# Attention step of a transformer block on one core: value products behind the scores, out projection ahead of the query transposes

## The chip, the cores and the metric

The kernel runs on one core of a Trainium2 chip (trn2). The time is the device time of one execution in microseconds; three runs of the kernel before are given, and one more execution was profiled.

## The reference, cut to what matters

The block is feed-forward (a mixture of experts), attention, feed-forward again, on 8 sequences of 256 tokens with 256 features, all in float32. The change touches attention alone:

```python
x = x + 0.5 * ffn(layernorm(x))
x = x + attention(layernorm(x))
x = x + 0.5 * ffn(layernorm(x))

def attention(h):                       # 16 heads, for each of 8 sequences
    cq    = rms_norm(h @ w_qa.T)                  # 192 query latents
    ckv   = h @ w_kva.T                           # 64 key/value latents, 64 for the rotary key
    q     = cq @ w_qb.T;  q_pe = rotate(q_pe);  k_pe = rotate(ckv[64:])
    kv    = rms_norm(ckv[:64]) @ w_kvb.T
    s     = mask(q @ k.T * scale)                 # causal
    return concat(softmax(s) @ v) @ w_o.T
```

The kernel folds the key weights into the query weights and the value weights into the output weights, so keys and values are the 64 latents themselves.

## The kernel before

Attention is software-pipelined by hand over 8 sequences and, in each, 4 steps of 4 heads (`gi` 0 to 3; `c` counts steps over all sequences). The first and the last sequence stand by themselves, the six between are a loop over two. Each engine has an instruction queue of its own that runs strictly in order; engines wait for each other by semaphores. So the order in which an engine's queue is written decides what stands behind a wait.

A step `c` does three things at once: scores and softmax of its own 4 heads, the queries of step `c + 1`, and the value products and out projection of step `c - 1`. Before the change TensorE runs in a step, in this order:

1. `scores` for three units: unit 0 (4 heads, the first 128 queries against the first 128 keys), units 1 and 2 (2 heads each, the last 128 queries against all keys), into PSUM banks 0, 1, 2 (lines 808 and 435 to 437);
2. `queries` of the next step, halves j = 0 and 1, into banks 6 and 7 (five products each, last one at line 786);
3. `head_outputs` of the step before, the value products (lines 831 and 834), into bank 4;
4. `transpose_queries(c + 1, 0)`, `transpose_probs(c, 0)`, `transpose_queries(c + 1, 1)` (lines 792 and 823);
5. `out_projection` of the step before (twelve products at lines 435 to 437, weights `wvo`), then `transpose_probs` of units 1 and 2.

VectorE adds the mask and takes the maxima of each unit (`maxima`, lines 1599 and 1600), takes reciprocals of the row sums (`reciprocals`, line 1605), rotates the queries (`rotate_queries`, lines 1585 to 1587), and forms the low halves of split numbers: `low_outputs` (`otl`, wanted by the out projection) and `low_queries` (`qtl`, wanted by scores of units 1 and 2 in the next step). ScalarE does the exponentials (line 1090), the copies of queries, transposed queries and transposed probabilities out of PSUM (`copy_queries`, `high_queries`, `copy_probs`), and `high_outputs` (line 1107). GpSimd scales the probabilities by the reciprocals (`probabilities`, line 1818) and adds the two products of the rotation to the queries (`add_rotation`, line 1812); `transpose_queries` waits for the latter.

Beside this each sequence prepares the next one: in step 0 `variances` and `normalise` of its rows (VectorE), in step 1 `transpose_x` (TensorE line 762), `high_x`, `low_x`, in step 2 `down_projections` (the first product at line 435 with `wqa`), `copy_latents`, `mean_squares` (line 1061), `squares_eps`, GpSimd's `rms_of`, `rotate_key` (lines 1553 to 1555), `latents` (1563 to 1567), in step 3 `transpose_latents` (line 777), `high_latents`, `low_latents`. Also, VectorE adds the finished attention to x in step 0 (`add_to_x`) and takes the variances for the second feed-forward in step 1 (`variances_ahead`, lines 1621 to 1629). In the first sequence VectorE also adds the first feed-forward's outputs to x, three tiles behind each step (`combine`).

## Time and profile before

| | |
|---|---|
| median of 3 runs | 828.7 us (827.82 to 831.75) |
| the profiled execution's own time | 828.61 us |
| its span, first to last instruction | 826.8 us |
| busy share of the span: TensorE, VectorE, ScalarE, GpSimd | 83%, 68%, 56%, 43% |
| mean granted TensorE clock | 0.947 of full speed |
| attention, from the first scores (239.11 us) to the last value products (631.56 us) | 392.45 us |

Times in the profile are microseconds from the span's start, DVE is VectorE, ACT ScalarE, POOL GpSimd, PE TensorE and PEld its weight loads. The name in a row is the tensor written and, behind the arrow, those read. A busy share is an average; what a step costs is read from the chain of instructions that hand over to each other in it. Rows that merge several instructions of a kind say so with a count (x4).

### The profile page before, as it was taken

Reading aid. Unit: us, or ns where it says so; the run is one execution under the profiler, and the core shown is the slowest. Engines: PE = TensorE matmul, PEld = TensorE weight load, DVE = VectorE, ACT = ScalarE, POOL = GpSimd, SP = SyncE. Lnnn points to the kernel's source line nnn. Section 1 sums busy time; section 2 is a strip of 40 time slices with the busy share of each in tenths; the row PEclk is TensorE's granted clock in tenths of the full one; section 3 lists DMA queues with packets and bytes.
Section 4 is the critical chain, followed back from the end, with each engine's and each line's share of the span. In section 5 each row is a group of like instructions: output and inputs, shape, how many; then the busy total and the mean of one; then the engine's idle time right before and its main releaser. Section 6 shows DMA issues by size and latency. Waiting matters only on the chain.

```text
span 826.8 us, 17066 instructions
## 1 busy us (share of the span) xinstructions
PE 684.9 (83%) x4582; PEld 599.7 (73%) x4582; DVE 565.0 (68%) x1737; ACT 460.8 (56%) x1466; POOL 354.8 (43%) x456
## 2 busy tenths in 40 slices
PE   4696879999478788898988889798898987599991
PEld 3586869988367667677777678677776976499981
DVE  5877747785457886777767766676664567377766
ACT  4772236665236656675756767666665551266650
POOL 1654615554023434443424534343441156255556
PEclk9897979999779999999999999999999999699996
DMA  9415539641502100000000000000001424244428
GB/s 328 151 69 207 194 92 270 182 126 65 185 1 77 40 1 2 1 2 1 0 0 0 0 0 0 0 0 0 2 1 38 173 88 149 85 131 133 125 88 291
DMA packets 39094, 68.13 MB, mean 82 GB/s; under 512 B 9792, under 2 KB 27680, under 8 KB 37216
## 3 DMA queue, kind: packets, MB, share of 16 engines
q1 hardware_dynamic: 32208, 48.15, 18.5%
q0 software_dynamic: 6816, 19.15, 6.2%
q8 instruction: 32, 0.52, 0.2%
q14 instruction: 38, 0.31, 0.1%
HBM read 41.85 MB, written 28.63 MB: 85 GB/s over the span
## 4 chain that ended last, share of the span: by engine, by line
PE 32%; issue 30%; POOL 17%; DVE 9%; ACT 5%; DMA 4%; SPq 1%; POOLq 0%; DVEq 0%; ACTq 0%
PE B L435 8%; POOL prob L1818 7%; PE B L437 6%; PE B L436 6%; POOL xs_d L1743 5%; POOL qsb L1812 3%; PE B L672 2%; DVE nmax L1600 1%; PE B L792 1%; DMA small<-in_small 1%; DVE B L1599 1%; PE B L715 1%; ACT prob L1090 1%; PE B L697 1%; PE B L714 1%
## 5 line engine op out<-in xcount | busy, mean ns | idle before, releaser
L1818 POOL TENSOR_TENSOR prob<-prob,rcp 128x512 f32<-128x512 f32 x96 | 99.0, 1045 | 179.0 <-DVE rcp L1605 179.0
L1090 ACT ACTIVATE prob<-B,nmax 128x128 f32<-128x128 f32 (+1 forms) x256 | 104.8, 430 | 56.0 <-DVE nmax L1600 56.0
L1775 POOL DMA_INDIRECT yt_d<-yb,dest x78 | 77.4, 992 | 87.7 <-ACT yb L1022 77.4
L1743 POOL DMA_INDIRECT xs_d<-xn,slot x64 | 64.5, 1008 | 67.4 <-DVE slot L1320 38.0
L1600 DVE TENSOR_REDUCE nmax<-B 128x2 f32<-128x512 f32 (+1 forms) x96 | 66.4, 692 | 3.3
L792 PE MATMUL B<-ident,qsb 128*128 128x128 f32 x256 | 39.5, 277 | 32.3 <-POOL qsb L1812 32.3
L1599 DVE TENSOR_TENSOR B<-B,mask 128x256 f32<-128x256 f32 (+1 forms) x96 | 49.3, 514 | 22.2 <-PE B L808 22.2
L435 PE MATMUL B<-gs_h,xh 128*128 128x352 f32 (+1 forms) x128 | 47.0, 367 | 20.0 <-DVE xl L1188 16.5
L435 PE MATMUL B<-we_h,rxh 128*128 x156 | 59.9, 384 | 3.1 <-DVE rxl L1188 1.4
L792 PEld LDWEIGHTS B<-ident,qsb 128*128 128x128 f32 x256 | 28.6, 142 | 46.1 <-issue 46.0
L1188 DVE TENSOR_TENSOR rxl<-B,rxh 128x256 fp32r<-128x256 f32 x78 | 33.1, 425 | 37.0 <-ACT rxh L1002 36.6
L1101 ACT COPY pt<-B 128x256 f32<-128x256 f32 x64 | 24.5, 382 | 58.5 <-PE B L823 58.5
L823 PE MATMUL B<-ident,prob 128*128 128x128 f32 x384 | 54.6, 280 | 2.2 <-POOL prob L1818 2.0
L1090 ACT ACTIVATION_READ_ACCUMULATOR prob<-B,nmax 128x1 f32 x256 | 54.7, 214 | 0.0
L1009 ACT ACTIVATE rsilu<-B 128x176 f32<-128x176 f32 x78 | 24.8, 318 | 50.6 <-PE B L437 50.6
L436 PE MATMUL B<-we_l,rxh 128*128 x156 | 51.9, 333 | 0.0
L435 PE MATMUL B<-wvo_h,oth 128*128 128x256 f32 x128 | 40.1, 314 | 14.2 <-DVE otl L1188 13.9
L437 PE MATMUL B<-we_h,rxl 128*128 x156 | 51.8, 332 | 0.0
L1812 POOL TENSOR_TENSOR qsb<-qsb,rt 128x256 f32<-128x256 f32 x64 | 45.2, 727 | 9.4 <-DVE rt L1587 9.4
L1022 ACT ACTIVATE yb<-B,sel 128x256 f32<-128x256 f32 x78 | 37.1, 476 | 18.7 <-PE B L715 18.1
L823 PEld LDWEIGHTS B<-ident,prob 128*128 128x128 f32 x384 | 45.2, 144 | 3.1 <-POOL prob L1818 2.5
L672 PE MATMUL B<-ident,xs 128*128 128x128 f32 x156 | 31.6, 286 | 17.4 <-DMA xs<-xs_d 17.4
(235 smaller groups left out, 2398.9 us busy)
## 6 DMA issues: line engine op xcount, KB each, us to landing
xs<-xs_d SPq DMA_DIRECT2D x78, 136.0 KB
yg<-yt_d SPq DMA_DIRECT2D x16, 256.0 KB, 4.3
we_raw<-in_we SPq DMA_DIRECT2D x4, 704.0 KB, 10.9
xs_d<-in_padrows SPq DMA_DIRECT2D x16, 136.0 KB
keep_d<-web SPq DMA_DIRECT2D x2, 1024.0 KB, 9.4
wo_raw<-in_wo SPq DMA_DIRECT2D x2, 1024.0 KB, 8.8
yg_kv<-yt_d SPq DMA_DIRECT2D x8, 256.0 KB, 2.9
web<-keep_d SPq DMA_DIRECT2D x2, 1024.0 KB, 10.9
```

Of the source, the lines that this page charges most:

```text
L435: mm(out_, lh, rh, start=start, stop=False, **kw)
L436: mm(out_, lh, rl, start=False, stop=False, **kw)
L437: return mm(out_, ll, rh, start=False, stop=stop, **kw)
L792: last = tr(B[6 + j][:, h * P:(h + 1) * P], qsb[:, j, h, :], ident[:, :])
L823: last = tr(B[PROB_BANK[u]][:, i * P:(i + 1) * P], prob[:, u, src * P:(src + 1) * P], ident[:, :])
L1090: last = fn(prob[:, u, i * w:(i + 1) * w], B[u][:, i * w:(i + 1) * w], ACT.Exp, bias=nmax[:, u, i:i + 1], accum_out=rsum[:, u, i:i + 1])
L1599: link(V.tensor_tensor(diag, diag, mask[:, :].unsqueeze(1).broadcast_to([P, nh, P]), ALU.add))
L1600: V.tensor_reduce(nmax[:, u, 0:nh], s_, AX.X, ALU.max, negate=True).then_inc(v_m, 1)
L1743: G.indirect_dma_start(out=xs_d[:, :], out_offset=bass.IndirectOffsetOnAxis(slot[:, t, j:j + 1], 0), in_=xn[:, t, :], in_offset=None).then ...
L1775: G.indirect_dma_start(out=yt_d[:, :], out_offset=bass.IndirectOffsetOnAxis(dest[:, s % 4:s % 4 + 1], 0), in_=yb[:, s % NY, :], in_offset= ...
L1812: G.tensor_tensor(qsb[:, j, :, KVL:P], qsb[:, j, :, KVL:P], rt2[:, j, :, :], ALU.add).then_inc(g_q, 1)
L1818: G.tensor_tensor(place, place, rcp[:, u, 0:nh].unsqueeze(2).broadcast_to([P, nh, 512 // nh]), ALU.mult).then_inc(g_n, 1)
```

## The change

It moves instructions in the queues of four engines; none is added or left out. TensorE: `transpose_x` and `down_projections` of the next sequence move from ahead of the scores to behind unit 0, and `transpose_latents` to behind unit 2; `head_outputs` moves ahead of `queries`, and `out_projection` ahead of the query transposes. ScalarE: `high_outputs` moves behind the exponentials of unit 0, `copy_queries` behind those of unit 1, `mean_squares` behind those of unit 0. VectorE: `low_outputs` moves behind the first reciprocal, `rotate_queries` behind the second; `low_x` stands behind unit 0's maxima, `low_latents` behind unit 1's; `latents` is cut in two, with `low_queries` between the halves. GpSimd: unit 1's `probabilities` and, in step 2, `rms_of` move ahead of `add_rotation`.

```diff
--- before.py
+++ after.py
@@ -762,8 +762,10 @@
                             last = tr(B[6 + j][:, k * P:(k + 1) * P], xn2[:, j, k * P:(k + 1) * P], ident[:, :])
                         last.then_inc(t_ax, 1)
 
-                def down_projections(b):
+                def down_projections(b, c=None):
                     for j in range(2):
+                        if c is not None:
+                            queries_read(c, j)
                         pe.wait_ge(v_ax, 2 * b + j + 1)
                         for k in range(KH):
                             last = split3(mm, B[6 + j][:, 0:QA], xh[j][:, k, :], xl[j][:, k, :],
@@ -871,20 +873,16 @@
                     for gi in range(NHG):
                         c = NHG * b + gi
                         end = last and gi == NHG - 1
-                        if gi and not last:
-                            queries_read(c, 1)
-                            (transpose_x, down_projections, transpose_latents)[gi - 1](b + 1)
                         for u in range(NUNIT):
                             scores(c, u, par)
-                        for j in range(2):
-                            if end:
-                                break
-
-                            if gi == 0 or last:
-                                queries_read(c, j)
-                            else:
-                                pe.wait_ge((v_ax, a_qa, v_at)[gi - 1], 2 * b + j + 3)
-                            queries((gi + 1) % NHG, par if gi < NHG - 1 else 1 - par, j)
+
+                            if u == 0 and gi == 1 and not last:
+                                queries_read(c, 1)
+                                transpose_x(b + 1)
+                            if u == 0 and gi == 2 and not last:
+                                down_projections(b + 1, c)
+                            if u == 2 and gi == 3 and not last:
+                                transpose_latents(b + 1)
                         if first and gi == 0:
                             pe.wait_ge(sp_a2[1], 16)
                             output_weights(2)
@@ -892,6 +890,17 @@
                             output_weights(3)
                         else:
                             head_outputs(c - 1, (gi - 1) % NHG, par if gi else 1 - par)
+                        for j in range(2):
+                            if end:
+                                break
+
+                            if gi == 0 or last:
+                                queries_read(c, j)
+                            else:
+                                pe.wait_ge((v_ax, a_qa, v_at)[gi - 1], 2 * b + j + 3)
+                            queries((gi + 1) % NHG, par if gi < NHG - 1 else 1 - par, j)
+                        if not (first and gi == 0):
+                            out_projection(c - 1, (gi - 1) % NHG, b if gi else b - 1)
                         if not end:
                             transpose_queries(c + 1, 0)
                         if first and gi == 0:
@@ -899,8 +908,6 @@
                         transpose_probs(c, 0)
                         if not end:
                             transpose_queries(c + 1, 1)
-                        if not (first and gi == 0):
-                            out_projection(c - 1, (gi - 1) % NHG, b if gi else b - 1)
                         if first and gi == 0:
                             pe.wait_ge(v_aw, 10)
                         transpose_probs(c, 1)
@@ -1148,19 +1155,20 @@
                                 high_x(b + 1)
                             if gi == 2:
                                 copy_latents(b + 1)
-                                mean_squares(b + 1)
                             if gi == 3:
                                 high_latents(b + 1, 1 - par)
                         exponentials(c, 0)
-                        if not end:
-                            copy_queries(c + 1)
-                        exponentials(c, 1)
-                        exponentials(c, 2)
+                        if gi == 2 and not last:
+                            mean_squares(b + 1)
                         if first and gi == 0:
                             high_output_weights(2)
                             high_output_weights(3)
                         else:
                             high_outputs(c - 1, (gi - 1) % NHG)
+                        exponentials(c, 1)
+                        if not end:
+                            copy_queries(c + 1)
+                        exponentials(c, 2)
                         if not end:
                             high_queries(c + 1, 0)
                         copy_probs(c, 0)
@@ -1554,17 +1562,18 @@
                     V.tensor_tensor(kr[:, :, 1, 0:half], kpe[:, :, half:DR], sin[:, :, 0:half], ALU.mult)
                     link(V.tensor_tensor(kr[:, :, 1, half:DR], kpe[:, :, 0:half], sin[:, :, half:DR], ALU.mult))
 
-                def latents(b, par):
-
-                    dve.wait_ge(g_rr, b + 1)
-                    for j in range(2):
+                def latents(b, par, js=range(2)):
+                    if 0 in js:
+                        dve.wait_ge(g_rr, b + 1)
+                    for j in js:
                         r0, r1 = rr[:, j, 0:1], rr[:, j, 1:2]
                         flat = cq[:, j, :, :].rearrange("p k n -> p (k n)")
                         V.tensor_scalar(flat[:, 0:QLR], qa[:, j, 0:QLR], r0, None, ALU.mult)
                         V.tensor_scalar(flat[:, QLR:2 * P], qa[:, j, P:QLR], r0, None, ALU.mult)
                         V.tensor_scalar(flat[:, 2 * P:2 * P + KVL], qa[:, j, QLR:QLR + KVL], r1, None, ALU.mult)
                         V.tensor_scalar(vlat[par][j][:, :], qa[:, j, QLR:QLR + KVL], r1, None, ALU.mult)
-                    V.tensor_tensor(cq[:, :, 2, KVL:P], kr[:, :, 0, :], kr[:, :, 1, :], ALU.add).then_inc(v_cq, 1)
+                    if 1 in js:
+                        V.tensor_tensor(cq[:, :, 2, KVL:P], kr[:, :, 0, :], kr[:, :, 1, :], ALU.add).then_inc(v_cq, 1)
 
                 def low_latents(b, par):
                     for j in range(2):
@@ -1668,30 +1677,31 @@
                                 if first:
                                     dve.wait_ge(v_c, 2 * TPS)
                                 variances(b + 1)
-                            if gi == 1:
-                                low_x(b + 1)
-                            if gi == 3:
-                                low_latents(b + 1, 1 - par)
                         for u in range(NUNIT):
                             maxima(c, u)
-                            if u == 0 and gi == 2 and not last:
-                                squares_eps(b + 1)
+                            if u == 0 and gi == 1 and not last:
+                                low_x(b + 1)
+                            if u == 1 and gi == 3 and not last:
+                                low_latents(b + 1, 1 - par)
                         reciprocals(c, 0)
-                        if not end:
-                            rotate_queries(c + 1)
-                        reciprocals(c, 1)
-                        reciprocals(c, 2)
                         if gi == 2 and not last:
-                            rotate_key(b + 1)
+                            squares_eps(b + 1)
                         if first and gi == 0:
                             low_output_weights(2)
                             low_output_weights(3)
                         else:
                             low_outputs(c - 1, (gi - 1) % NHG)
+                        reciprocals(c, 1)
+                        if not end:
+                            rotate_queries(c + 1)
+                        reciprocals(c, 2)
                         if gi == 2 and not last:
-                            latents(b + 1, 1 - par)
+                            rotate_key(b + 1)
+                            latents(b + 1, 1 - par, (0,))
                         if not end:
                             low_queries(c + 1)
+                        if gi == 2 and not last:
+                            latents(b + 1, 1 - par, (1,))
                         if gi == 0 and not last:
                             normalise(b + 1)
                         if gi == 0 and not first:
@@ -1828,12 +1838,12 @@
                         if gi == 0:
                             if not last:
                                 rstd_of(b + 1)
+                        probabilities(c, 0)
                         if gi == 2 and not last:
                             rms_of(b + 1)
-                        probabilities(c, 0)
+                        probabilities(c, 1)
                         if not (last and gi == NHG - 1):
                             add_rotation(c + 1)
-                        probabilities(c, 1)
                         probabilities(c, 2)
                         if gi == 1 and not first:
                             rstd_ahead(b - 1)
```

## Rows read from the trace of the kernel before

**Rows 1.** Who waited for whom, whole span: total us, times, longest.

```profile
PE B L792 <- POOL qsb L1812: 32.3, 32, 2.7
...
PE B L435 <- DVE otl L1188: 13.9, 8, 1.9
```

**Rows 2.** Timeline of TensorE, a plain step: start us, us, what.

```profile
598.70 1.06 PE L808 MATMUL B<-kt,qt 128*128 128x128 f32 x8
...
605.38 0.63 PE L792 MATMUL B<-ident,qsb 128*128 128x128 f32 x4 [0.52 <-POOL qsb L1812]
...
606.93 0.39 PE L435 MATMUL B<-wvo_h,oth 128*128 128x256 f32 x1
...
608.46 1.04 PE L823 MATMUL B<-ident,prob 128*128 128x128 f32 x8
609.33 1.06 PE L808 MATMUL B<-kt,qt 128*128 128x128 f32 x8
```

**Rows 3.** Timeline of VectorE, the same step.

```profile
599.80 0.70 DVE L1599 TENSOR_TENSOR B<-B,mask 128x512 f32<-128x512 f32 x1 [1.07 <-PE B L808]
...
603.27 0.17 DVE L1605 RECIPROCAL rcp<-rsum 128x4 f32<-128x4 f32 x1
...
608.25 0.74 DVE L1621 BATCH_NORM_STATS2 f<-x 128x6 f32<-128x256 f32 x2
```

**Rows 4.** Timeline of GpSimd, the same step.

```profile
603.51 1.04 POOL L1818 TENSOR_TENSOR prob<-prob,rcp 128x512 f32<-128x512 f32 x1 [6.21 <-DVE rcp L1605]
604.51 1.42 POOL L1812 TENSOR_TENSOR qsb<-qsb,rt 128x256 f32<-128x256 f32 x2
```

**Rows 5.** Timeline of ScalarE, the same step.

```profile
605.54 0.61 ACT L1107 CAST oth<-B 128x512 fp32r<-128x512 f32 x1
...
606.53 0.59 ACT L1098 COPY pt<-B 128x512 f32<-128x512 f32 x1
```

**Rows 6.** Timeline of TensorE, the marks of the steps in two whole sequences.

```profile
303.12 0.65 PE L762 MATMUL B<-ident,xn 128*128 128x128 f32 x4
...
314.19 0.39 PE L435 MATMUL B<-wqa_h,xh 128*128 128x320 f32 x1
...
328.63 0.82 PE L777 MATMUL B<-ident,cq 128*128 128x128 f32 x6
...
351.93 0.60 PE L762 MATMUL B<-ident,xn 128*128 128x128 f32 x4
...
400.75 0.60 PE L762 MATMUL B<-ident,xn 128*128 128x128 f32 x4
...
450.90 0.60 PE L762 MATMUL B<-ident,xn 128*128 128x128 f32 x4
```

**Rows 7.** Busy time in stretches: us, PE, PEld, DVE, ACT, POOL, granted clock, DMA.

```profile
389.35:390.70 1.35, 1.35 (x15) 1.35 (x14) 1.16 (x6) 0.81 (x4) 0.00 (x0) 1.00 0.00 0
...
399.68:402.78 3.10, 3.10 (x30) 3.10 (x29) 2.09 (x7) 1.75 (x6) 0.00 (x0) 1.00 0.00 0
...
608.25:609.66 1.41, 1.41 (x15) 1.41 (x14) 1.23 (x7) 0.57 (x3) 0.00 (x0) 1.00 0.00 0
...
365.51:366.80 1.29, 1.29 (x14) 1.29 (x13) 0.82 (x2) 1.28 (x8) 0.00 (x0) 1.00 0.00 0
...
374.91:376.62 1.71, 1.57 (x13) 1.57 (x14) 1.71 (x11) 0.00 (x0) 0.00 (x0) 1.00 0.00 0
...
379.96:380.98 1.02, 1.02 (x8) 0.77 (x7) 1.01 (x3) 0.35 (x1) 0.00 (x0) 1.00 0.00 0
...
251.72:254.18 2.46, 2.23 (x20) 2.26 (x21) 2.36 (x8) 0.65 (x2) 0.00 (x0) 1.00 0.19 51
```

**Rows 8.** VectorE on the key's rotation: count, ns min/median/max, first and last start.

```profile
L1554 DVE TENSOR_TENSOR kr<-qa,sin x8: 218/1056/1058, 225.0 to 570.2; 128x64 f32<-128x64 f32 x8
```

**Rows 9.** The same view of stretches, where the granted clock is 0.50.

```profile
425.00:426.00 1.00, 1.00 (x7) 1.00 (x7) 1.00 (x4) 0.00 (x0) 0.00 (x0) 0.50 0.00 0
...
524.00:526.00 2.00, 2.00 (x11) 2.00 (x11) 1.03 (x4) 0.00 (x0) 0.00 (x0) 0.50 0.00 0
```

More of the change, by code:

```diff
@@ L873, in sequence @@
                         end = last and gi == NHG - 1
-                        if gi and not last:
-                            queries_read(c, 1)
-                            (transpose_x, down_projections, transpose_latents)[gi - 1](b + 1)
                         for u in range(NUNIT):
                             scores(c, u, par)
+                            if u == 0 and gi == 1 and not last:
[5 more added lines that the diff above has]
+                                transpose_latents(b + 1)
+                        if first and gi == 0:
+                            pe.wait_ge(sp_a2[1], 16)
+                            output_weights(2)
+                            pe.wait_ge(v_aw, 7)
+                            output_weights(3)
+                        else:
+                            head_outputs(c - 1, (gi - 1) % NHG, par if gi else 1 - par)
                         for j in range(2):
@@ L887, in sequence @@
                             queries((gi + 1) % NHG, par if gi < NHG - 1 else 1 - par, j)
-                        if first and gi == 0:
-                            pe.wait_ge(sp_a2[1], 16)
-                            output_weights(2)
-                            pe.wait_ge(v_aw, 7)
-                            output_weights(3)
-                        else:
-                            head_outputs(c - 1, (gi - 1) % NHG, par if gi else 1 - par)
+                        if not (first and gi == 0):
+                            out_projection(c - 1, (gi - 1) % NHG, b if gi else b - 1)
                         if not end:
```

## Prediction

> **What bounds the kernel now.** Read the list of waits first, for TensorE: its query transposes waited for GpSimd's rotation add 32 times, once in each step, 32.3 us in all [rows 1]. So a step is set neither by one engine's work nor by TensorE alone, but by a ring that runs through all engines and closes on itself. The next view is the timeline of one step with nothing of the next sequence in it, in the last sequence. It takes 609.33 - 598.70 = 10.63 us [rows 2], and its ring can be read off, each piece from the start of one instruction to the start of the next one in the ring:
>
> - scores of unit 0 to the first mask: 599.80 - 598.70 = 1.10 [rows 2, 3];
> - masks and maxima of three units on VectorE, to the first reciprocal: 603.27 - 599.80 = 3.47 [rows 3];
> - the reciprocal and its hand-over to GpSimd: 603.51 - 603.27 = 0.24 [rows 3, 4];
> - scaling of unit 0: 604.51 - 603.51 = 1.00 [rows 4];
> - the first of two rotation adds and its hand-over: 605.38 - 604.51 = 0.87 [rows 2, 4];
> - three groups of transposes and a wait for `otl`: 606.93 - 605.38 = 1.55 [rows 2];
> - out projection: 608.46 - 606.93 = 1.53 [rows 2];
> - the last eight transposes: 609.33 - 608.46 = 0.87 [rows 2].
>
> The sum is 10.63. TensorE's only waits in it are the 0.52 in the row and some 0.28 for `otl` (1.55 less three groups of about 0.42), so its own work is about 9.83.
>
> Last come the marks of a whole sequence [rows 6]: step 1 (from `transpose_x`) 314.19 - 303.12 = 11.07, step 2 (from `down_projections`) 328.63 - 314.19 = 14.44, step 3 (from `transpose_latents`) with the following step 0, 351.93 - 328.63 = 23.30; in all 48.81. Another sequence takes 450.90 - 400.75 = 50.15 [rows 6], 1.34 more. The stretches show why: at 425 the granted clock is 0.50, the 1.2 GHz level, and at 524 again [rows 9]; both lie in a step 2, where TensorE waits longest for `otl` (13.9 us in 8 waits, [rows 1]).
>
> **The change, part by part. The plain step.** The out projection (1.53) leaves the ring: it runs in TensorE's wait for the queries. Its 0.28 wait for `otl` is covered too, because `low_outputs` now stands right behind the first reciprocal, ahead of the end of `queries`. Added to the ring is unit 1's scaling on GpSimd, which now stands ahead of the rotation add: another 1.00, at the price of unit 0's. From the query transposes to the next scores there were 1.55 - 0.28 + 0.87 = 2.14. Here a wait comes up that was covered: the transposes of unit 2 write the bank that unit 0's copy reads, and this copy ends at 606.53 + 0.59 = 607.12, 1.74 behind the first query transpose [rows 2, 5]; with some 0.1 of hand-over, and half of the eight transposes (0.43) behind it, I take 2.27. New ring: 1.10 + 3.47 + 0.24 + 1.00 + 1.00 + 0.87 + 2.27 = 9.95, a gain of 0.68. TensorE's own 9.83 is the floor. Value products, queries and ScalarE's moved copies cost nothing while this ring is the longer; queued behind the value products are the queries, and these are ready some 1.5 us before TensorE's turn for the transposes.
>
> **What loses its cover on VectorE.** `low_queries` used to be done under the out projection. VectorE was free for other work at 608.25, 2.87 behind the query transposes, and wanted next for the mask at 609.33 + 1.10 = 610.43: 2.18 of slack [rows 2, 3]. Now the mask comes at 2.27 + 1.10 = 3.37 behind the transposes: 0.50 of slack. Whatever VectorE does there beyond 0.50 delays the ring one to one.
>
> - Step 0: `variances`, 1.35 (the first of [rows 7]): 0.85 late. 9.95 + 0.85 = 10.80.
> - Step 1: `normalise`, `add_to_x` and, now behind the first maxima, `low_x`: 2.09 busy [rows 7]. 1.59 late, 11.54 against 11.07: this step loses. `transpose_x` waits some 0.6 for `normalise`; behind it stand only scores that VectorE isn't ready for.
> - Step 2: `variances_ahead` 1.41 [rows 7], 0.91 late. On ScalarE `mean_squares` (1.28 [rows 7]) stands ahead of unit 1's exponentials, and unit 1's scaling now stands ahead of the rotation. If ScalarE had slack this would cost nothing; I take nearly all of it, since unit 1's reciprocal and GpSimd's turn for it come out within some 0.1 of each other in the plain step. 9.95 + 0.91 + 1.24 = 12.1 against 14.44. GpSimd's `rms_of` runs in that same wait. What goes is the long wait for `otl` behind `rotate_key`, and the time for which `down_projections` held back the scores of unit 0.
> - Step 3: `rotate_key` and half of `latents` stand ahead of `low_queries`. Its three operations took little while GpSimd was idle (218 ns) and 1,056 ns beside the scaling [rows 8]. Placed beside two rotation adds and one scaling, they end when GpSimd does, 1.8 to 2.0 behind the query transposes; 0.7 of `latents` (four of nine instructions in 1.71 [rows 7]) and `low_queries` (0.6) follow, then 1.0 of `latents`: free at some 4.2, so 0.8 late. `low_latents` (1.02 [rows 7]) between the maxima comes on top. 9.95 + 0.8 + 1.02 = 11.77.
>
> The Trainium skill ("SBUF — State Buffer", Terms) says VectorE and GpSimd take a port pair in turns, each for a whole instruction, and that the loser "fully blocks". The row of 1,056 ns, about one scaling long, agrees. By it GpSimd can be held by VectorE as well, some 0.2 for each of two operations, and the sequence would be 0.2 to 0.4 longer than by the sum here.
>
> A sequence is then 11.54 + 12.1 + 11.77 + 10.80 = 46.2 against 48.81, 2.6 less. Bounds: with `rotate_key` at its undisturbed price and `mean_squares` hidden, 44.2; with 0.4 more on GpSimd and `rotate_key` held for one scaling more (1.0), 47.6. I take the middle, since the new place lies beside GpSimd's work as the old one did.
>
> **Whole attention.**
>
> - Six sequences in the loop at 2.6: 15.6.
> - The clock fell in two of them, 1.34 each [rows 6, 9]; TensorE's longest new wait in a step is under 1 us by the walk above, so I count both back: 2.7.
> - First sequence: `combine` is 2.46 a step [rows 7], of which 1.67 (2.18 - 0.50) has lost its cover, less the 0.68: 1.0 lost in each of the four places where a step follows it, less 2.3 from its step 2: a loss of 1.7.
> - Last sequence: step 0 gains 0.68; step 1 pays `add_to_x` (about 0.7 of 2.09, 0.2 beyond the slack), step 2 pays `variances_ahead` (0.91): 0.68 + 0.48 - 0.23 = 0.9. In its last step the out projection no longer stands between unit 0's and the other transposes: 1.5.
>
> 15.6 + 2.7 - 1.7 + 0.9 + 1.5 = 19.0. The profiled execution took 828.61, a tenth below the median, so nothing is corrected: 828.6 - 19.0 = 809.6, said as 809.5. The feed-forward halves, DMAs and their queues are untouched; `combine`'s loads wait for tiles that it frees, and run a ring of three ahead as before.
>
> **Rivals.**
>
> - *The backlog on VectorE eats half.* `combine` and the steps' extra work run with less slack than I give them, or TensorE stands still so long in the first sequence that its clock falls (2.7 us waits come out in its step 3): three falls at 1.34 are 4.0, and the high bound of a sequence (1.4 more) is 8.4 over six. 809.5 + 4 to 12: 814 to 822. For it: VectorE's slack is 0.50. Against it: each delay was counted once already.
> - *The ring goes, TensorE bounds.* If VectorE's extra work were hidden after all, four steps of 9.95 and some 3 us of the next sequence's products make 42.8: 3.4 less in each of six, 789. Against it: masks and maxima can't overtake in VectorE's queue.
> - *The next sequence's latents come late and hold everything.* `transpose_latents` stands in TensorE's queue ahead of value products and queries, `high_latents` ahead of ScalarE's exponentials, `low_latents` between VectorE's maxima. If GpSimd stretched the nine operations of `latents` as it did `rotate_key` (0.84 each), they would be 7.6 late, 0.8 of it covered: 6.8 for each of seven sequences, 48 against the 19 gained: 857. It turns the sign from a delay of some 3.5. For it: the 1,056 ns. Against it: `latents` ran with GpSimd idle (0.00 busy [rows 7]), and in the new order GpSimd has one scaling left by then. The rule of the Trainium skill cited above would make it so only while GpSimd runs.
> - *The change leaves the ring as it is*, because the out projection waits for `otl` and the transposes behind it: no change, 828. Against it: the cast that `otl` needs (0.61 [rows 5]) now follows unit 0's exponentials, some 1.2 us ahead of need.
>
> **Chances.** The forecast (803 to 815) 0.66, the eaten half 0.17, TensorE as bound 0.05, late latents 0.06, no change 0.06. Eight times in ten: 801 to 820, the forecast and most of the first rival; a sequence of 44.2 would need both low bounds at once, 797, and is left out. A measurement here tells about 0.5% (4 us) from nothing: faster 0.88, same 0.06, slower 0.06.
>
> **What would show it.** Right: a plain step of the last sequence near 9.95, the query transposes following the out projection with a wait under 0.6; two scalings on GpSimd before the adds; steps 0 and 1 no shorter than before, with VectorE busy up to the first mask; step 2 near 12; no stretch in the loop at granted clock 0.50. Wrong: waits of TensorE for `tl`, `qtl` or `xn` above 1 us, steps 0 and 1 of a sequence over 12, or a clock that falls in the first sequences.

## The result, and the profile after

The changed kernel takes 807.26 us (805.57 to 808.42, 4 runs) against 829.10 (827.82 to 831.75, 4 runs) for the kernel before: a ratio of 0.972, 95% interval 0.9695 to 0.9744. The prediction was 809.5 with a range of 801 to 820. The profiled execution took 806.32 us with a span of 804.5; that of before took 828.61.

Where the time went, by the first scores of attention and the last value products in the two traces: attention took 392.45 us before and 372.03 after, 20.42 less (predicted 19.0). The loop's six sequences, without their first step, lost 19.95 of it (predicted 15.6 + 2.7), the last sequence 2.98 (predicted 2.4), and the first sequence with the step behind it grew by 2.5 (predicted 1.7). The other 1.9 us lie outside attention, where nothing was changed: 1.2 ahead of it and 0.7 behind. In the traces of this document's kernels the first scores come anywhere from 237.8 to 241.6 us, so I take this for the difference between two executions.

The list of waits, whole span, in the changed kernel (what waited for what: us in all, times, longest):

```profile
PE B L794 <- POOL qsb L1822: 14.7, 30, 1.5
```

The wait of the query transposes was 32.3 us [rows 1] and is 14.7; the line for `otl`, 13.9 us in 8 waits [rows 1], has left the list's head. Here is the plain step of the last sequence, in the timelines of TensorE, VectorE and GpSimd (start us, us, what), as in [rows 2 to 4]:

```profile
579.52 1.06 PE L810 MATMUL B<-kt,qt 128*128 128x128 f32 x8
...
585.73 0.28 PE L435 MATMUL B<-wvo_h,oth 128*128 128x256 f32 x1
...
587.22 0.63 PE L794 MATMUL B<-ident,qsb 128*128 128x128 f32 x4
...
589.58 1.06 PE L810 MATMUL B<-kt,qt 128*128 128x128 f32 x8
```

```profile
580.62 0.70 DVE L1608 TENSOR_TENSOR B<-B,mask 128x512 f32<-128x512 f32 x1
...
584.09 0.17 DVE L1614 RECIPROCAL rcp<-rsum 128x4 f32<-128x4 f32 x1
```

```profile
584.33 2.04 POOL L1828 TENSOR_TENSOR prob<-prob,rcp 128x512 f32<-128x512 f32 x2 [5.36 <-DVE rcp L1614]
586.33 0.74 POOL L1822 TENSOR_TENSOR qsb<-qsb,rt 128x256 f32<-128x256 f32 x1
```

The ring reads as predicted: 1.10 to the mask, 3.47 to the reciprocal, 0.24, two scalings of 1.00, and 587.22 - 586.33 = 0.89 for the add. But the out projection, begun at 585.73, ends just there too: the query transposes show no wait. From them to the next scores it is 589.58 - 587.22 = 2.36 (predicted 2.27). The step is 10.06, not 9.95, and it is TensorE's own work from end to end. The busy times of this step say so, first before, then after (us, PE, PEld, DVE, ACT, POOL, clock, DMA):

```profile
598.70:609.33 10.63, 10.07 (x72) 8.15 (x71) 7.48 (x22) 7.13 (x27) 4.42 (x5) 1.00 0.01 2
```

```profile
579.52:589.58 10.06, 10.06 (x73) 8.30 (x71) 7.28 (x19) 7.13 (x27) 4.46 (x5) 1.00 0.01 2
```

TensorE was busy 10.07 before as well, so its floor could have been read there.

A whole sequence in TensorE's timeline: the first scores of steps 0 to 3, of the next step 0 and of the next step 1, and the query transposes between them:

```profile
340.06 1.06 PE L810 MATMUL B<-kt,qt 128*128 128x128 f32 x8
...
348.47 0.63 PE L794 MATMUL B<-ident,qsb 128*128 128x128 f32 x4 [0.57 <-POOL qsb L1822]
...
350.81 1.06 PE L810 MATMUL B<-kt,qt 128*128 128x128 f32 x8
...
359.83 0.63 PE L794 MATMUL B<-ident,qsb 128*128 128x128 f32 x4 [0.30 <-POOL qsb L1822]
...
362.18 1.06 PE L810 MATMUL B<-kt,qt 128*128 128x128 f32 x8
...
372.13 0.63 PE L794 MATMUL B<-ident,qsb 128*128 128x128 f32 x4 [0.34 <-POOL qsb L1822]
...
374.48 1.06 PE L810 MATMUL B<-kt,qt 128*128 128x128 f32 x8
376.89 0.82 PE L779 MATMUL B<-ident,cq 128*128 128x128 f32 x6
...
383.59 0.63 PE L794 MATMUL B<-ident,qsb 128*128 128x128 f32 x4 [0.52 <-POOL qsb L1822]
...
386.09 1.15 PE L810 MATMUL B<-kt,qt 128*128 128x128 f32 x8
...
396.71 1.06 PE L810 MATMUL B<-kt,qt 128*128 128x128 f32 x8
```

Steps 0 to 3 take 10.75, 11.37, 12.30 and 11.61 (predicted 10.80, 11.54, 12.1, 11.77). From 350.81 to 396.71 a sequence is 45.90 (predicted 46.2; before 48.81 or 50.15, [rows 6]). TensorE waits some 0.3 to 0.6 a step for GpSimd and for little else: the half microseconds in the brackets are all that is left of the ring.

The granted clock by stretches, in the changed kernel:

```profile
298.00:304.00 6.00, 4.44 (x25) 4.44 (x26) 3.25 (x12) 3.90 (x15) 4.45 (x5) 0.72 0.00 0
304.00:610.00 306.00, 292.33 (x2018) 240.69 (x2015) 234.15 (x641) 222.02 (x809) 134.24 (x158) 1.00 0.00 1
```

The two falls in the loop [rows 9] are gone. A third fall of before, in its very last step, which the prediction did not count, is gone too; the stretch of before:

```profile
626.00:630.00 4.00, 3.76 (x19) 3.36 (x20) 0.74 (x2) 0.91 (x2) 1.81 (x2) 0.57 0.00 0
```

One fall has come, in the step behind the first sequence, after a long wait of TensorE for `otl`. TensorE in the changed kernel, there and in the step ahead of it:

```profile
283.82 0.51 PE L435 MATMUL B<-wq_h,th 128*128 128x512 f32 x1 [2.42 <-DVE tl L1196]
...
299.56 0.46 PE L435 MATMUL B<-wvo_h,oth 128*128 128x256 f32 x1 [2.50 <-DVE otl L1196]
...
302.17 1.05 PE L794 MATMUL B<-ident,qsb 128*128 128x128 f32 x4
```

The 2.42 for `tl` and this fall are two of the signs that the prediction had named as wrong. A third came too: steps 0 and 1 of the first sequence are over 12, at 12.79 and 13.14 (13.30 and 13.34 before). All of them lie in the first sequence and the step behind it, none in the steps behind those.

### The profile page after: what moved, and what is told of

Same layout as the page of the kernel before. It is cut to its first block, busy times and chain, and to the rows that moved or that the text cites. A ratio compares the mean times of both kernels' runs of the same rounds, so it can differ in the third digit from the quotient of the medians.

```text
span 804.5 us, 17060 instructions
## 1 busy us (share of the span) xinstructions
PE 687.4 (85%) x4582; PEld 598.8 (74%) x4582; DVE 569.3 (71%) x1737; ACT 460.1 (57%) x1466; POOL 357.0 (44%) x456
## 4 chain that ended last, share of the span: by engine, by line
PE 37%; issue 25%; POOL 18%; DVE 9%; DMA 5%; ACT 4%; SPq 1%; POOLq 0%; DVEq 0%; ACTq 0%
PE B L435 9%; POOL prob L1828 8%; PE B L437 7%; PE B L436 7%; POOL xs_d L1753 5%; POOL qsb L1822 3%; PE B L672 2%; PE B L825 2%; DVE nmax L1609 2%; PE B L794 1%; DVE B L1608 1%; PE B L752 1%; DMA yg<-yt_d 1%; DMA small<-in_small 1%; PE B L715 1%
## 5 line engine op out<-in xcount | busy, mean ns | idle before, releaser
L1196 DVE TENSOR_TENSOR qtl<-B,qth 128x512 fp32r<-128x512 f32 x32 | 22.1, 690 | 62.5 <-ACT qth L1087 62.5
L435 PE MATMUL B<-gs_h,xh 128*128 128x352 f32 (+1 forms) x128 | 46.5, 363 | 18.3 <-DVE xl L1196 14.7
L825 PE MATMUL B<-ident,prob 128*128 128x128 f32 x384 | 56.5, 275 | 0.3 <-ACT pt L1105 0.3
L794 PE MATMUL B<-ident,qsb 128*128 128x128 f32 x256 | 39.8, 278 | 14.7 <-POOL qsb L1822 14.7
L436 PE MATMUL B<-we_l,rxh 128*128 x156 | 51.6, 331 | 0.0
L825 PEld LDWEIGHTS B<-ident,prob 128*128 128x128 f32 x384 | 43.5, 142 | 5.1 <-issue 4.1
L436 PE MATMUL B<-gs_l,xh 128*128 128x352 f32 (+1 forms) x128 | 43.9, 343 | 0.0
## 6 DMA issues: line engine op xcount, KB each, us to landing
we_raw<-in_we SPq DMA_DIRECT2D x4, 704.0 KB, 11.1
```

Source lines behind the costliest of these rows:

```text
L435: mm(out_, lh, rh, start=start, stop=False, **kw)
L436: mm(out_, lh, rl, start=False, stop=False, **kw)
L794: last = tr(B[6 + j][:, h * P:(h + 1) * P], qsb[:, j, h, :], ident[:, :])
L825: last = tr(B[PROB_BANK[u]][:, i * P:(i + 1) * P], prob[:, u, src * P:(src + 1) * P], ident[:, :])
```

## The experiments

All times are medians; the kernel before was run beside each group of kernels (829.5 to 830.9). "The changed kernel" is the one above, 807.26.

**Which of the parts carries the gain.** Three kernels that undo one part each, one that undoes two, and two that make one part alone in the kernel before.

GpSimd's order alone undone:

```diff
                         probabilities(c, 0)
...
-                        probabilities(c, 1)
                         if not (last and gi == NHG - 1):
                             add_rotation(c + 1)
+                        probabilities(c, 1)
                         probabilities(c, 2)
```

> The changed kernel with one edit: GpSimd adds the rotation to the queries ahead of scaling unit 1, as before the change. Theory of the prediction (the second scaling, 1.00 us, stands on the ring by itself): the query transposes come up to 1.0 earlier wherever TensorE isn't the bound, so steps 0, 1 and 3 fall to about 10.1, 10.6 and 10.9, some 2.2 a sequence, and the whole to about 790. Rival (VectorE's rotation of the queries, behind unit 1's reciprocal, is ready no earlier than that scaling ends, so GpSimd would only stand idle): 0.1 to 0.2 a step at most, 803 to 808; slower than that only if unit 1's scaling becomes late in its place.

822.42 us, ratio 0.992 (0.9881 to 0.9955): 15 slower than the changed kernel, outside the ranges of both expectations; it is the case that the rival left open, that unit 1's scaling becomes late in its place. Plain steps are 11.1. GpSimd and TensorE in the one that begins at 580.73:

```profile
587.47 0.75 POOL L1822 TENSOR_TENSOR qsb<-qsb,rt 128x256 f32<-128x256 f32 x1 [0.88 <-DVE rt L1596]
...
589.25 2.04 POOL L1828 TENSOR_TENSOR prob<-prob,rcp 128x512 f32<-128x512 f32 x2
```

```profile
588.41 0.60 PE L794 MATMUL B<-ident,qsb 128*128 128x128 f32 x4
...
591.34 0.66 PE L825 MATMUL B<-ident,prob 128*128 128x128 f32 x4 [0.34 <-POOL prob L1828]
```

The add now stands idle 0.88 us for VectorE's rotation, so the scalings of units 1 and 2 begin only at 589.25, and the transposes of these probabilities wait for them. The query transposes gain nothing: 588.41 - 580.73 = 7.68 behind the scores, against 587.22 - 579.52 = 7.70. Unit 1's scaling, which the prediction charged to the ring at 1.00, fills a hole that the add leaves. Taking it off the ring gives nothing back.

The out projection alone undone (behind the second query transposes again):

```diff
-                        if not (first and gi == 0):
-                            out_projection(c - 1, (gi - 1) % NHG, b if gi else b - 1)
                         if not end:
                             transpose_queries(c + 1, 0)
...
                             transpose_queries(c + 1, 1)
+                        if not (first and gi == 0):
+                            out_projection(c - 1, (gi - 1) % NHG, b if gi else b - 1)
```

> The changed kernel with one edit: the out projection goes back behind the second query transposes. Theory (its 1.53 us return to the ring, but VectorE gets back 1.5 of cover for its extra work): plain steps 11.3, steps 0 to 3 about 11.3, 11.4, 12.7, 12.4, a sequence 47.8 against 45.9, the whole about 822. Rival (VectorE's cover plays no part): every step 1.3 longer, a sequence 51, the whole near 848. Rival (the out projection's place is not what matters): 807.

835.99 us, ratio 1.0085 (1.0053 to 1.0117): 29 slower than the changed kernel, slower than before, and between the 822 of the theory and the 848 of its rival. A plain step is 11.4, a sequence of the loop 49.3. Its waits, 305 to 560 us:

```profile
PE B L794 <- POOL qsb L1822: 34.3, 21, 3.5
```

The changed kernel has 8.8 in the same stretch. This is the ring again, now with two scalings in it and 1.5 us of out projection behind the wait.

TensorE's order of the next sequence's products alone undone:

```diff
+                        if gi and not last:
+                            queries_read(c, 1)
+                            (transpose_x, down_projections, transpose_latents)[gi - 1](b + 1)
                         for u in range(NUNIT):
                             scores(c, u, par)
-                            if u == 0 and gi == 1 and not last:
...
-                                transpose_latents(b + 1)
```

> The changed kernel with only TensorE's order of the next sequence's products undone: row transposes, down projections and latent transposes ahead of the step's scores again, nothing moved on the other engines. Theory: each starts the ring later by its own length (about 1.0, 1.95 and 0.75, the last also by a wait for the latents, about 0.8), less what TensorE then does not have to do later: +1 to +2 a sequence, 814 to 821. Rival: the steps are set by TensorE's own work, which is the same in both orders: 805 to 809.

836.10 us, ratio 1.0064 (1.0041 to 1.0087): 29 slower, far above both expectations. Steps 0 to 3 (here a product ahead of the scores counts to the step before) are 12.56, 13.29, 13.72 and 11.18. TensorE's timeline:

```profile
358.72 0.66 PE L762 MATMUL B<-ident,xn 128*128 128x128 f32 x4 [1.14 <-DVE xn L1538]
...
370.64 0.41 PE L435 MATMUL B<-wqa_h,xh 128*128 128x320 f32 x1 [0.57 <-DVE qtl L1191]
...
385.54 0.85 PE L779 MATMUL B<-ident,cq 128*128 128x128 f32 x6 [1.68 <-DVE cq L1571]
```

Each product waits for VectorE (1.14, 0.57, 1.68) and takes 0.5, 1.9 and 0.7, and scores and maxima wait with it. Behind the first scores the same products run while VectorE is at its maxima. The expectation had the products' own length, and for the last one a wait; it had not seen that the others wait as well. The prediction did not price this placement by itself at all.

Both undone together, to see whether these 29 and 29 are separate terms:

> The changed kernel with two parts undone together: the out projection behind the second query transposes again, and TensorE's next-sequence products ahead of the scores again. Each alone cost about 29 us (to 836.0 and 836.1). If the costs are separate terms, they add: 862 to 868. If both only lengthen the same ring, so that one hides part of the other, 840 to 855.

854.67 us, ratio 1.0287 (1.0252 to 1.0322): 47 above the changed kernel, not 58. They overlap by some 10 us, so they are not terms of a sum. Some 5 of the 47 come with the clock: it falls to 0.50 in two sequences of this loop, which take 54.14 where three of the others take 51.6. TensorE's waits for the query transposes, in the same stretch, are about as long as with the out projection alone undone:

```profile
PE B L794 <- POOL qsb L1817: 36.7, 19, 2.5
```

Now the parts alone. The kernel before, with only the out projection ahead (it is left out behind the second query transposes):

```diff
...
+                        if not (first and gi == 0):
+                            out_projection(c - 1, (gi - 1) % NHG, b if gi else b - 1)
                         if not end:
                             transpose_queries(c + 1, 0)
```

> The kernel before with one edit: the out projection moves ahead of the query transposes, nothing else. Theory (it has to wait for the low half of the outputs, which VectorE and ScalarE make last in the old order, and the transposes then stand behind it): in a plain step the projection starts where it did, at 8.23, and the transposes 3.08 later than before, with 2.27 to the next scores: 12.0 against 10.63, and the whole 840 to 870. Rival (the move itself is the gain, the rest is small): 815 or less.

918.02 us, ratio 1.106 (1.1020 to 1.1107), worse than either expectation. Waits (330 to 560) and a stretch of it:

```profile
PE B L435 <- DVE otl L1188: 41.4, 15, 4.0
```

```profile
400.00:500.00 100.00, 78.05 (x479) 66.02 (x477) 55.53 (x157) 52.47 (x187) 33.10 (x39) 0.88 0.00 0
```

Value products behind the queries give `otl` too late; the projection then stands in TensorE's queue and holds everything behind it, and in these long waits the clock falls (0.88 in this stretch; the kernel before shows 1.00 from 304 to 420).

The kernel before, with only the placement of the products (and VectorE's `low_x` and `low_latents` behind maxima, which go with it):

```diff
-                        if gi and not last:
-                            queries_read(c, 1)
-                            (transpose_x, down_projections, transpose_latents)[gi - 1](b + 1)
                         for u in range(NUNIT):
                             scores(c, u, par)
+                            if u == 0 and gi == 1 and not last:
...
+                                transpose_latents(b + 1)
```

> The kernel before with only the placement: TensorE's next-sequence products between and behind the scores, and VectorE's low halves of rows and latents behind the first and second maxima. Theory: in the order of before the queries stand right behind the scores and take the banks of these products, so they now wait for ScalarE and VectorE to empty them (1 to 2 us a step), and most of the 4.6 us a sequence that the placement is worth beside the other moves is given back: 815 to 830. Rival: the placement is worth the same by itself, 798 to 806. If the banks' waits are worth more than the gain: above 832.

841.69 us, ratio 1.0125 (1.0096 to 1.0154): slower than before. The waits for banks, on which the theory rested, do not show; there is one of 1.00 for `tl` in a step 3. The longest waits are again those for `otl`. TensorE in a step 2, and the stretch that follows:

```profile
377.78 0.63 PE L794 MATMUL B<-ident,qsb 128*128 128x128 f32 x4 [0.98 <-POOL qsb L1819]
...
381.23 0.39 PE L435 MATMUL B<-wvo_h,oth 128*128 128x256 f32 x1 [1.95 <-DVE otl L1195]
```

```profile
382.00:385.00 3.00, 3.00 (x16) 3.00 (x16) 1.41 (x6) 0.51 (x2) 0.00 (x0) 0.50 0.00 0
```

The down projections push the value products back to 375.29, 6.5 behind the scores at 368.80, and VectorE makes `otl` only at 380.48, behind three rotations of the key beside GpSimd's work (2.7 us). TensorE waits 0.98 and 1.95, and its clock falls to the 1.2 GHz level, in this sequence and at the same place in four others of the loop's six, where before it fell in two. Step 2 takes 15.7 to 16.3 in these five and 14.84 in the first of the loop, where the clock stays, against 13.26 before: so the order alone costs 1.6 there, and the clock 0.9 to 1.5 on top. Steps 0 and 1 gain 0.45 and 1.1 (10.62 and 11.38 against 11.07 and 12.48), step 3 loses 0.7 to 1.3, and a sequence is 51.0 against 48.8 or 50.15. In the changed kernel the value products run right behind the scores and `low_outputs` stands early on VectorE; that this is why neither move meets the wait there is argued, not tested: the places of the value products and of ScalarE's and VectorE's instructions were not undone by themselves.

**Which terms of a sequence are real.** VectorE's and GpSimd's extras of the changed kernel moved under TensorE's transposes:

```diff
-                                variances(b + 1)
                         for u in range(NUNIT):
                             maxima(c, u)
...
                         reciprocals(c, 2)
...
+                        if gi == 0 and not first:
+                            add_to_x(b - 1)
+                        if gi == 0 and not last:
...
+                            variances(b + 1)
+                        if gi == 1 and not first:
+                            variances_ahead(b - 1)
...
                             low_queries(c + 1)
```

Three of the four groups of `combine` go ahead of `low_queries` too, and GpSimd's `rstd_of` goes to the end of step 0.

> The changed kernel with VectorE's extra work (the variances, the addition to x, the variances ahead, the first sequence's additions of three of its four steps) moved from behind the low half of the queries to the 2.4 us for which VectorE waits ahead of it; GpSimd's inverse deviation of the next rows goes behind the last scaling. Theory (this work delays the maxima one to one, since VectorE has only 0.5 of slack): steps 0, 1 and 2 lose 0.75, 0.7 and 0.9, a sequence is 43.5, the first sequence gains some 5, the whole 782 to 790. Rival (TensorE's own work or another wait bounds these steps): 800 to 807.

799.43 us, ratio 0.9636 (0.9597 to 0.9674): just under the rival's 800 to 807, 9 above the theory's 790. Step 0 in this kernel, TensorE and VectorE, and VectorE in the changed kernel:

```profile
340.14 1.06 PE L810 MATMUL B<-kt,qt 128*128 128x128 f32 x8
350.23 1.06 PE L810 MATMUL B<-kt,qt 128*128 128x128 f32 x8
```

```profile
341.23 0.70 DVE L1608 TENSOR_TENSOR B<-B,mask 128x512 f32<-128x512 f32 x1 [0.49 <-PE B L810]
```

```profile
341.88 0.70 DVE L1608 TENSOR_TENSOR B<-B,mask 128x512 f32<-128x512 f32 x1
```

Step 0 falls from 10.75 to 10.09: the mask comes 341.23 - 340.14 = 1.09 behind the scores, where it came 341.88 - 340.06 = 1.82 behind them. That is the prediction's backlog on VectorE, shown. Steps 1 and 2 fall only from 11.37 to 11.14 and from 12.30 to 12.15, and more than half of the expected gain stays out (8 us came of 17 to 25). What is left of them is, for the most part, TensorE's own work, 10.72 and 11.95 in the busy times of steps 1 and 2:

```profile
350.23:361.37 11.14, 10.72 (x77) 8.77 (x76) 9.61 (x28) 7.96 (x29) 5.44 (x7) 1.00 0.01 1
361.37:373.52 12.15, 11.95 (x85) 10.11 (x83) 9.45 (x24) 9.02 (x37) 6.15 (x8) 1.00 0.01 2
```

ScalarE's mean squares, for which the prediction charged 1.24 to step 2, moved behind the last exponentials (VectorE's `squares_eps`, GpSimd's `rms_of` and both halves of `latents` go later with them):

```diff
                         exponentials(c, 0)
-                        if gi == 2 and not last:
-                            mean_squares(b + 1)
...
                         exponentials(c, 2)
+                        if gi == 2 and not last:
+                            mean_squares(b + 1)
```

> The changed kernel with ScalarE's mean squares of the next latents moved from behind the first exponentials to behind the last ones in step 2; VectorE's small addition, GpSimd's power and both halves of the latents follow later. Step 2 is 12.30 us in the changed kernel. Theory (the prediction's term): the 1.24 us of mean squares stand in step 2's ring, so step 2 falls by about 1.1 to 11.2 and the kernel to about 799 to 801. Rival: ScalarE waits there for the head outputs anyway (the hole is as long as the mean squares), and TensorE's own work of step 2 (a plain step's 10.06 and 1.95 of down projections) is the bound: step 2 not below 12.0, step 3 longer by up to 0.7 because the latents come later, 804 to 811.

812.39 us, ratio 0.9764 (0.9710 to 0.9819). Step 2 is 12.23 against 12.30, step 3 is 12.18 to 12.33 against 11.46 to 11.61. The rival holds (the time lies just above its range): the mean squares cost nothing where they stand, and what goes later with them costs step 3 0.7.

VectorE's rotation of the key moved from beside GpSimd's work to a place where GpSimd is idle:

```diff
                             maxima(c, u)
...
+                            if u == 0 and gi == 2 and not last:
+                                rotate_key(b + 1)
...
                         if gi == 2 and not last:
-                            rotate_key(b + 1)
-                            latents(b + 1, 1 - par, (0,))
+                            latents(b + 1, 1 - par)
                         if not end:
                             low_queries(c + 1)
-                        if gi == 2 and not last:
-                            latents(b + 1, 1 - par, (1,))
```

> The changed kernel with VectorE's rotation of the next key in step 2 moved to right behind the first maxima, where VectorE waits and GpSimd is idle, and both halves of the latents ahead of the low halves of the queries. Theory: the rotation is slow (2.0 us) because GpSimd runs beside it, and takes about 0.8 there; step 3's maxima start at about 0.9 behind the scores in place of 1.59, so step 3 falls from 11.6 towards TensorE's own 10.8 and the kernel to 800 to 803. Rival: step 3 is held by something else (the latents' high and low halves ahead of the queries), and what VectorE saves is slack: 804 to 808.

808.42 us, ratio 0.9719 (0.9663 to 0.9774): no change. The costliest groups (busy us, mean ns), first of the changed kernel, then of this one:

```profile
L1563 DVE TENSOR_TENSOR kr<-qa,sin 128x64 f32<-128x64 f32 x8 | 7.7, 968 | 0.0
L1555 DVE TENSOR_SCALAR mse<-ms 128x4 f32<-128x4 f32 x8 | 5.8, 728 | 3.2 <-ACT cq L1068 3.2
...
L1562 DVE TENSOR_TENSOR kr<-qa,sin 128x64 f32<-128x64 f32 x8 | 5.4, 679 | 0.0
```

```profile
L1562 DVE TENSOR_TENSOR kr<-qa,sin 128x64 f32<-128x64 f32 x8 | 1.7, 218 | 0.0
L1563 DVE TENSOR_TENSOR kr<-qa,sin 128x64 f32<-128x64 f32 x8 | 1.7, 217 | 0.0
...
L1555 DVE TENSOR_SCALAR mse<-ms 128x4 f32<-128x4 f32 x8 | 1.2, 146 | 0.8 <-ACT cq L1068 0.8
```

The mechanism is as told: 968 and 679 ns beside GpSimd, 217 and 218 without it. But step 3 stays at 11.4 to 11.6 and step 2 grows by 0.27 (the rotation now stands between the maxima). VectorE in this kernel, from the end of a step 2 into the step 3 that begins at 376.22:

```profile
374.40 1.08 DVE L1573 TENSOR_SCALAR cq<-qa,rr 128x64 f32<-128x64 f32 x1
...
377.31 0.70 DVE L1608 TENSOR_TENSOR B<-B,mask 128x512 f32<-128x512 f32 x1 [0.15 <-PE B L810]
...
383.15 0.17 DVE L1614 RECIPROCAL rcp<-rsum 128x2 f32<-128x2 f32 x1 [0.23 <-ACT prob L1097]
```

Part of the saving is lost at once: the latents have moved up beside GpSimd, and one of them now takes 1.08 us (0.25 in the changed kernel). Still the mask comes 377.31 - 376.22 = 1.09 behind the scores, in place of 1.59, and waits for them. What VectorE saved there is slack all the same: unit 1's reciprocal comes 6.93 behind the scores, against 6.80 in the changed kernel, and now waits for ScalarE.

**A faster version.** The kernel with the extras under TensorE's transposes (799.43 us) and the move of the key together, with the variances ahead of `add_to_x`:

> The earlier version with VectorE's extras ahead of the low halves of the queries (799.4 us), with the key's rotation behind the first maxima as well, and the next sequence's variances ahead of the addition to x, so that the normalised rows are ready earlier. Theory: 0.8 in step 3 and about 0.3 in step 1, seven times: 791 to 794. Rival: only the smaller of the two parts shows, 796 to 799; if neither, 798 to 801.

799.83 us, ratio 0.9627 (0.9575 to 0.9678): no gain over the 799.43, as the rival had it if neither part shows. Step 1 fell to 11.05, step 2 rose to 12.57.

Then the first sequence, in the kernel of 799.43 with the variances ahead of `add_to_x`. Its 12 row additions go from VectorE to GpSimd's queue, behind the last scaling of each step, where GpSimd is idle for some five microseconds; the key's rotation stays where the changed kernel has it:

```diff
-                                combine(0, t)
...
                         probabilities(c, 2)
...
+                        if first:
+                            for t in range(4 + 3 * gi, 7 + 3 * gi):
+                                combine_first(t)
```

> The version with VectorE's extras ahead of the low halves of the queries (799.4 us), with the twelve row additions of the first attention sequence (x += yg) moved from VectorE to the end of each step on GpSimd, and the next variances ahead of the addition to x. Theory: the first sequence's steps (12.5 to 15 us against 10.1 to 12.2 later) are long because these additions, some 2.7 us a step, stand ahead of VectorE's maxima; without them the first four steps lose about 2 each: 788 to 794. Rival: GpSimd's additions slow VectorE or come before the scalings too late: 797 to 802.

795.36 us, ratio 0.9572 (0.9549 to 0.9594): the fastest, between the ranges of the theory and of the rival. One of the 24 additions, in GpSimd's timeline:

```profile
253.13 0.73 POOL L1828 TENSOR_TENSOR x<-x,yg_kv 128x256 f32<-128x256 f32 x1
```

The first five steps take 60.0 us (12.84, 11.59, 12.17, 13.33, 10.10), against 64.6 in the version without this move and 67.0 in the changed kernel. The gain is 4 of the 8 expected. Step 3 keeps most of its length, 13.33 against 13.84 in the changed kernel. One of the latents ahead of it, on VectorE, in the changed kernel and in this one:

```profile
276.59 0.25 DVE L1573 TENSOR_SCALAR cq<-qa,rr 128x64 f32<-128x64 f32 x1
```

```profile
277.00 0.72 DVE L1573 TENSOR_SCALAR cq<-qa,rr 128x64 f32<-128x64 f32 x1
```

The 2.4 us of additions are gone from VectorE, but four of the eight scalings of the latents, which now run beside GpSimd's additions, take 0.7 each in place of 0.25 to 0.32, and the mask comes only 0.5 earlier (3.49 behind the scores in place of 3.99).

## Why the prediction was right, point by point

- **The ring and its cut.** Right, piece by piece, up to the query transposes. The out projection runs in TensorE's wait, and its own `otl` is ready. In the plain step the transposes' end was mis-sized: 2.36 in place of 2.27, and TensorE's floor is 10.06 in place of 9.83: the 0.28 taken for a wait for `otl` was mostly no idle time, as the 10.07 busy us of before show. So the rival "TensorE bounds" is true of this step; its 789 is not, since the next sequence's products and the waits of a sequence come to 45.90 - 4 x 10.06 = 5.7, more than the 3 us that it took for them.
- **Unit 1's scaling, 1.00.** It stands in the ring, but is no cost that could be had back: with the adds ahead of it again the kernel is 15 us slower.
- **VectorE's backlog.** Right in step 0: 10.75 against 10.80, and 10.09 with the backlog taken away. Two small errors cancel in it: the plain step is 0.11 longer than predicted, the backlog 0.73 (1.82 - 1.09) and not 0.85.
- **Step 1**, 11.37 against 11.54: only 0.2 to 0.3 can be had by moving VectorE's work (11.14 and 11.05). Most of what I put down to VectorE is TensorE's: 10.06 and the row transposes.
- **Step 2**, 12.30 against 12.1: right number, wrong terms. The mean squares' 1.24 are hidden (12.23 without them). 10.06 and 1.86 of down projections (370.64 to 372.50 in the kernel with the products ahead) are 11.9, and 0.34 is TensorE's wait.
- **Step 3**, 11.61 against 11.77: right number, one term wrong. `rotate_key` ends when GpSimd does, as the walk had it, but its 0.8 is 0.5 (1.59 - 1.09) and is not what holds the step. The rule of the Trainium skill ("SBUF — State Buffer", Terms), that of VectorE and GpSimd one blocks the other for a whole instruction, fits the duration: 217 ns against 968. The longer sequence that the prediction worked out from it, by 0.2 to 0.4, did not come. TensorE's own is 10.06 and 0.74 (the transposes of the latents). The other 0.8 stays open: `low_latents` between the maxima, 1.0 long, delays unit 0's reciprocal and so GpSimd, but that was only argued; with the mask 0.5 earlier, unit 1's reciprocal waits for ScalarE, which copies the latents ahead of its exponentials.
- **The clock.** Both falls in the loop went, as counted. A third, in the last step of before, went uncounted and is part of why the last step gained 2.0 and not 1.5. The rival's fall came once, in the step behind the first sequence, and is in its 2.5: at the low clock the out projection took 302.17 - 299.56 = 2.61, where the plain step has 587.22 - 585.73 = 1.49.
- **First and last sequence.** +2.5 against +1.7, -2.98 against -2.4: the signs right, both sizes under a microsecond off, but not in the places where the forecast had them. Steps 0 to 2 of the first sequence are 0.2 to 0.5 shorter than before; its step 3 is 2.27 longer, with the 2.42 of waiting for `tl`, and the step behind it 1.23 longer, with the fall of the clock. That `combine` lengthens two of these steps is shown by the version that moves it: step 1 falls from 12.91 to 11.59, the step behind the first sequence from 11.32 to 10.10. In step 3 the clock changes too, and step 0 stays at 12.84.
- **What the prediction lacked.** It summed parts as if each had its own price. Undone one by one they cost 15, 29 and 29 us, 73 together, of a change worth 22; made alone in the kernel before, two of them cost 11 and 88. Its sum came out because it walked the finished order, and in part by luck: in steps 1 and 2 it charged to VectorE and ScalarE about what is TensorE's own work.

## What to carry to other kernels

When several engines' queues are written out by hand, walk the whole new order of a step once, and don't add up the worth of its moves: here both moves that were made alone made the kernel slower. A product put ahead of a wait must have its own input ready there; what makes it ready (here the value products, early) has to move first. Before a term is charged to an engine, add up TensorE's own work for that step: once the ring is that short, an engine's savings are slack.

## What was not expected of the hardware

- A 128x4 addition on VectorE, `squares_eps`, took 160 ns on the mean in the kernel before and 728 in the changed one, where it runs beside a GpSimd scaling; 146 with that apart. So this tiny instruction took as long there as the maxima of 128x512 do (692 ns). Which VectorE instructions pay moves with the order: with the key's rotation taken away from GpSimd's work, the latents paid.
- In the kernel with the placement alone (841.69) TensorE waited 0.98 and 1.95 us and then showed a granted clock of 0.50 for 3 us, in five of the loop's six sequences. In the changed kernel TensorE waited up to 0.6 a step in the loop, and the clock stayed at 1.00 from 304 us to the end of attention, also after a single wait of 1.49 for `otl` at 605.70.
